# Two attention stages moved beside the last two scan units, and the scans' products, loads and outputs reordered

### What does this kernel compute?

```python
def ssm_layer(x, A_log, Dp, W_dbc, W_dt, b_dt):            # scan, over 750, 375, 187 steps
    A = -exp(A_log)
    delta, Bm, Cm = split(x @ W_dbc.T, [1, 65])
    delta = softplus(delta @ W_dt.T + b_dt)
    h = associative_scan(h -> exp(delta * A) * h + delta * x * Bm)
    return sum_n(h * Cm) + Dp * x
for i in range(3):
    x = ssm_layer(x, ...)
    if i < 2: x = mean of pairs of steps
h = x
h = h + attention(layernorm(h))   # q, k, v = (x @ Wqkv.T + bqkv); q, k normalized per head and scaled;
                                  # kv_mod = k k v moments, kv = k v moments; y = q q kv_mod + q kv + sum v, divided
h = h + experts(layernorm(h))     # softmax gate, top 2 of 16 experts, silu(x w1) * (x w2) @ w3
```

### Which lines change?

Rounds 0 and 1 of the attention are taken out of its loop, which now starts with t = 2: the first norm of quarters 0 and 1 and the projection, bias, norms and scales of quarter 0 are issued in `period(26)` and `period(27)`; the direct products of the first quarter's queries go to round 2; quarter 0's projection uses PSUM banks 6 and 7; the first norm's waits, the memsets of ones and the squares move with them. In the scans, TensorE sums the product before it sums the outputs of the unit before, the quadratic product follows the mixed one, GpSimd finishes softplus ahead of the outputs' addition at a phase's change, the C rows of unit 25 go out a period earlier, softplus rows are spread ahead of C rows, and the inputs from 6000 on and the later parameters are loaded in smaller pieces, one at a period. The buffers of query and key features change places. The functions that move out of `attention()` are the same as before.

```diff
 ROWS = {-2: [(None, 0), (None, 1)]}
 for _n in range(-1, UNITS - 1):
     ROWS[_n] = [(_n + 1, _n + 3 if _n + 3 < LAST else None)]
+    if _n == LAST - 3:
+        ROWS[_n].append((_n + 2, None))
     if _n == LAST - 2:
-        ROWS[_n].append((Z_OF + LAST, LAST + 1))
+        ROWS[_n] = [(Z_OF + LAST, LAST + 1)]
...
+                def z_row(m, row):
+                    w = unit(m)[2]
+                    after(sp, relu_a, m - 1)
                     for b in range(2):
-                        sp.dma_start(Ct[c_of % 2][64 * b:64 * b + 64, :, 0:w],
+                        sp.dma_start(St[m % 2][64 * b:64 * b + 64, 0:w],
+                                     rowsd[i, row + b:row + b + 1, 0:w].to_broadcast([64, w])).then_inc(s_d[m % 2], 16)
+
+                def c_rows(m):
+                    w = unit(m)[2]
+                    after(sp, hc_v, STATIC * (m - 1))
+                    for b in range(2):
+                        sp.dma_start(Ct[m % 2][64 * b:64 * b + 64, :, 0:w],
                                      rowsd[i:i + 1, 2 * b:2 * b + 2, 0:w].to_broadcast([64, STATIC, w]))\
-                            .then_inc(c_d[c_of % 2], 16)
+                            .then_inc(c_d[m % 2], 16)
+
+                if c_of == 0:
+                    c_rows(c_of)
...
-                if k in (1, 2, 3):
-                    load(k + 3)
-                elif k == 4:
+                if k == 1:
+                    load(4)
+                elif 3 <= k < 11:
+                    load(k + 2)
+                elif k == 11:
                     sp.wait_ge(zeroed, 1)
-                    for dst, src in later:
-                        sp.dma_start(dst, src).then_inc(later_in, 16)
+                if 11 <= k < 11 + len(later):
+                    dst, src = later[k - 11]
+                    sp.dma_start(dst, src).then_inc(later_in, 16)
...
-                    ranks_and_quadratic(NP - 1)
+                    ranks(NP - 1)
+                    quadratic(NP - 1)
                     mixed(n + 1)
                     picks(NP - 1)
                 if q in (1, 2):
                     pe.wait_ge(dec_v, p * DECV + (3, 8)[q - 1])
                 for e in range(EVENT_AT[n], EVENT_AT[n + 1]):
                     rows(e)
+                if nxt and not new:
+                    summed(n + 1)
                 if old is not None:
                     sums(old, 0)
-                if k == 1:
-                    weighted_b(n + 1, 0)
-                if nxt and not new:
-                    summed(n + 1)
                 if q == 0:
                     pe.wait_ge(hc_v, STATIC * n + 1)
                     extreme_rows(p, pairs[1]).then_inc(dec_p, 1)
...
                     extremes_row(s)
                     extremes_spread(s)
                     bounds_transposed(s)
-                    ranks_and_quadratic(s)
+                    ranks(s)
+                    quadratic(s)
                     picks(s)
                     pe.wait_ge(dec_v, s * DECV + DECV)
-                if nxt and q != 0 and k != 1:
+                if n == LAST:
+
+                    pe.wait_ge(later_in, LATER)
+                    pe.wait_ge(rw_a, len(EVENTS))
+                    pe.wait_ge(xa_g, LAST)
+                    pe.wait_ge(more_g, MG[NP - 1])
+                    first_center(0)
+                    first_variance(0)
+                if nxt and q != 0:
                     weighted_b(n + 1, 0)
+                if n == LAST:
+                    project_qkv(0, 0)
+                    project_qkv(0, 1)
+                elif n == LAST + 1:
+                    project_qkv(0, 2)
+                    project_qkv(0, 3)
+                    first_center(1)
+                    first_variance(1)
                 if old is not None:
                     sums(old, 1)
                 if q == 0:
                     extremes_row(p)
                     weighted_b(n + 1, 0)
                 elif q == 1:
-                    ranks_and_quadratic(p)
+                    ranks(p)
                 if k == 0:
                     extremes_row(NP - 1)
                 elif n + 2 < UNITS:
-                    if last_of(n) is not None:
-                        sums(n, 0)
                     mixed(n + 2)
+                if q == 1:
+                    quadratic(p)
                 if last_of(n) is not None:
+                    sums(n, 0)
...
+                if n == LAST:
+                    first_squares(0)
+                    first_deviation(0)
+                elif n == LAST + 1:
+                    qk_squares(0)
+                    first_squares(1)
+                    qk_norms(0)
+                    first_deviation(1)
+                    k_linear(0)
...
-                for t in range(PERIODS):
+                act.wait_ge(xa_g, UNITS)
+                act.wait_ge(more_g, MG[NP])
+                q_linear(0)
+                for t in range(2, PERIODS):
...
-                if q == 2:
-                    ranked_and_quadratic(p)
-                if n == 0:
+                if n in (0, LAST):
                     recur(n, 0)
                 if nxt and k != 1:
                     product(n + 1)
                 if q == 1:
                     lowest(p)
+                elif q == 2:
+                    ranked_and_quadratic(p)
                 elif k == 1:
                     lowest(NP - 1)
                 if here:
-                    if n:
+                    if n not in (0, LAST):
                         recur(n, 0)
+                    if n == LAST + 1:
+                        v.wait_ge(later_in, LATER)
+                        qkv_bias(0, 0)
+                        qkv_bias(0, 1)
                     load(n, 1)
                 if q == 1:
                     smallest_delta(p)
...
                     smallest_delta(NP - 1)
                 if here:
                     read(n, 0)
+                if n == LAST + 1:
+                    qkv_bias(0, 2)
+                    qkv_bias(0, 3)
                 if k == 1:
                     classes(NP - 1)
                 elif nxt:
...
                     ranked_and_quadratic(NP - 1)
                 if nxt and k != 1:
                     output(n + 1)
+                if n == LAST:
+                    first_normalized(0)
                 if here:
                     read(n, 1)
                 if q == 0:
...
                     ranked_and_quadratic(s)
                     picks(s)
                 if n + 1 == UNITS:
+                    qk_sums(0)
                     last_add()
+                    qk_scale(0)
+                    first_normalized(1)
...
+                    if att in EARLY:
+                        q_products(att)
...
-                    if qkvs in EARLY:
-                        q_products(qkvs)
...
-                if n > 0 and n >= LAST - 2:
+                new = n > 0 and last_of(n - 1) is not None
+                if n >= LAST - 1:
                     add(n - 1)
-                    if last_of(n - 1) is not None:
+                    if new:
                         more_slots(last_of(n - 1))
                 if 0 <= n + 1 < UNITS:
                     softplus(n + 1)
+                if n < LAST - 1 and new:
+                    add(n - 1)
+                    more_slots(last_of(n - 1))
+                if 0 <= n + 1 < UNITS:
                     inputs(n + 1)
-                if 0 < n < LAST - 2:
+                if 0 < n < LAST - 1 and not new:
                     add(n - 1)
-                    if last_of(n - 1) is not None:
-                        more_slots(last_of(n - 1))
-                if n + 1 == UNITS:
+                if n == LAST:
+                    ones()
+                elif n + 1 == UNITS:
                     first_part(n)
```

More of the change, by code:

```diff
@@ L385, in spread_rows @@
                 c_of, s_of = EVENTS[k]
[L386 to L395, removed]
-                    for b in range(2):
-                        sp.dma_start(Ct[c_of % 2][64 * b:64 * b + 64, :, 0:w],
-                                     rowsd[i:i + 1, 2 * b:2 * b + 2, 0:w].to_broadcast([64, STATIC, w]))\
-                            .then_inc(c_d[c_of % 2], 16)
+                def z_row(m, row):
+                    w = unit(m)[2]
+                    after(sp, relu_a, m - 1)
+                    for b in range(2):
+                        sp.dma_start(St[m % 2][64 * b:64 * b + 64, 0:w],
[5 more added lines that the diff above has]
+                        sp.dma_start(Ct[m % 2][64 * b:64 * b + 64, :, 0:w],
+                                     rowsd[i:i + 1, 2 * b:2 * b + 2, 0:w].to_broadcast([64, STATIC, w]))\
+                            .then_inc(c_d[m % 2], 16)
+                if c_of == 0:
+                    c_rows(c_of)
+                if c_of is not None and c_of >= Z_OF:
+                    z_row(c_of - Z_OF, 0)
+                if s_of is not None:
+                    z_row(s_of, 4)
+                if c_of is not None and 0 < c_of < Z_OF:
+                    c_rows(c_of)
             load(0)
```

(213 more changed lines are left out.)

248 lines of the change are left out of this document (25 added, 223 removed).

### What does the profiler show before the change?

One profiled execution on the slowest core, in us unless ns is written; L12 is line 12 of the kernel. 1 busy time (PEld: TensorE's weight loads), 2 busy tenths in 40 slices (PEclk: granted clock), 3 DMA queues, 4 the chain that ended last, 5 costly groups with the idle time before them and its releaser, 6 DMA issues.

```text
span 835.0 us, 11071 instructions
## 1 busy us (share of the span) xinstructions
PE 728.1 (87%) x3474; PEld 360.5 (43%) x3474; DVE 549.6 (66%) x859; ACT 426.2 (51%) x761; POOL 440.1 (53%) x402
## 2 busy tenths in 40 slices
PE   5778898989899894745998888878999999999997
PEld 2334444545445452412776666742333333333332
DVE  3477899998889896475458888849354444454443
ACT  2767587868676873512354554443334433344332
POOL 1457668686868575723555555523344444443441
PEclk9989999999999997666999999999999999999999
DMA  3475443424344432132000000072584443444400
GB/s 129 139 225 154 105 120 91 133 80 113 94 114 112 112 96 76 37 88 52 2 1 1 3 3 4 3 147 59 122 178 95 90 88 85 89 100 99 105 1 19
DMA packets 29233, 70.19 MB, mean 84 GB/s; under 512 B 4387, under 2 KB 20079, under 8 KB 28527
## 3 DMA queue, kind: packets, MB, share of 16 engines
q1 hardware_dynamic: 28863, 68.77, 33.7%
q10 hardware_dynamic: 304, 0.63, 0.2%
HBM read 66.96 MB, written 2.43 MB: 83 GB/s over the span
## 4 chain that ended last, share of the span: by engine, by line
PE 44%; DVE 8%; ACT 2%; issue 1%; DVEq 0%; ACTq 0%
PE pair L818 21%; PE pair L839 11%; PE pair L721 4%; PE pair L704 3%; PE pair L753 2%; DVE big L1420 1%; PE pair L768 1%; PE pair L740 1%; PE pair L762 1%; PE pair L685 1%; DVE big L1425 0%; ACT big L1100 0%; DVE big L1438 0%; DVE big L1728 0%; DVE big L1475 0%
## 5 line engine op out<-in xcount | busy, mean ns | idle before, releaser
L1583 DVE TENSOR_TENSOR hidden<-pair,tmp 128x502 f32<-128x502 f32 (+1 forms) x192 | 121.6, 675 | 129.4 <-PE pair L818 104.9
L1702 POOL TENSOR_TENSOR hidden<-xs,big 128x502 f32<-128x502 f32 (+1 forms) x96 | 111.9, 1167 | 167.4 <-PE pair L818 146.8
L1153 ACT ACTIVATE tmp<-pair 128x502 f32<-128x502 f32 (+1 forms) x192 | 102.5, 586 | 157.2 <-PE pair L818 157.2
L1728 POOL TENSOR_TENSOR big<-big 94x512 f32<-94x512 f32 (+3 forms) x120 | 89.7, 781 | 78.0 <-DVE big L1485 71.2
L818 PE MATMUL pair<-xs,w 64*128 64x502 f32 (+1 forms) x384 | 107.4, 636 | 0.5 <-DVE big L1517 0.5
L818 PE MATMUL pair<-hidden,w 64*128 64x502 f32 (+1 forms) x384 | 98.3, 588 | 3.1 <-DVE hidden L1583 3.0
L1293 DVE TENSOR_TENSOR_SCAN pair<-tmp,pair 128x750 f32<-128x750 f32 (+1 forms) x56 | 95.9, 1713 | 0.3
L839 PE MATMUL pair<-hidden,w 128*64 128x502 f32 (+1 forms) x384 | 91.1, 596 | 0.0
L463 PE MATMUL pair<-big,work 128*128 128x512 f32 x112 | 65.6, 669 | 7.6 <-DVE work L1305 4.3
L1605 POOL TENSOR_TENSOR big<-big,work 128x750 f32<-128x750 f32 (+1 forms) x28 | 45.6, 1629 | 46.9 <-ACT big L896 46.6
L818 PEld LDWEIGHTS pair<-hidden,w 64*128 64x128 f32 x384 | 37.0, 188 | 49.8 <-issue 44.8
(11 more groups left out here) (185 smaller groups left out, 1281.4 us busy)
## 6 DMA issues: line engine op xcount, KB each, us to landing
big<-dispatched SPq DMA_DIRECT2D x40, 502.0 KB, 6.6
spread<-rowsd SPq DMA_DIRECT2D x48, 375.0 KB, 5.7
spread<-rowsd SPq DMA_DIRECT2D x48, 187.5 KB, 3.3
big<-in_x SPq DMA_DIRECT2D x3, 1500.0 KB, 9.3
big<-dispatched SPq DMA_DIRECT2D x8, 498.0 KB, 5.8
spread<-rowsd SPq DMA_DIRECT2D x8, 374.0 KB, 4.9
w<-in_w SPq DMA_DIRECT2D x5, 512.0 KB, 7.0
big<-in_x SPq DMA_DIRECT2D x4, 375.0 KB, 3.8
```

The lines of the kernel that those rows point to most:

```text
L1153: act.activation(sT[i % 4][:, 0:w], bank[BANK1[i]][:, 0:w], ACT.Silu).then_inc(silu_a, 1)
L1583: v.tensor_tensor(hidT[i % 8][:, 0:hi - lo], bank[BANK2[i]][:, 0:hi - lo], sT[i % 4][:, 0:hi - lo], ALU.mult)\
L1702: pool.tensor_tensor(xw[e % 4][:, 0:hi - lo], xs[:, lo:hi], wx[:, e, 0:hi - lo], ALU.mult)\
L1728: ins = eng.tensor_tensor(dst[:, :, at:at + H * m].rearrange("p u (h d) -> p u h d", d=m), t[:, :, :, 0:m], t[:, :, :, k:D], ALU.mult)
```

### How fast was the old version?

| | |
|---|---|
| three runs, median (lowest to highest) | 845.51 us (843.44 to 848.17) |
| profiled execution, its time and its span | 837.19 us, 835.0 us |
| PE, DVE, ACT, POOL busy, share of the span | 87%, 66%, 51%, 53% |
| 40 to 160 us (scans): DVE busy, PEclk | 101.15 of 120 us, 0.96 |
| 160 to 290 us (scans): DVE busy, PEclk | 114.27 of 130 us, 0.97 |
| 310 to 330 us (units 24, 25): DVE busy, PEclk | 13.13 of 20 us, 0.83 |
| 330 to 345 us: DVE busy, PEclk | 6.63 of 15 us, 0.50 |
| 345 to 360 us (units 26, 27): DVE busy, PEclk | 9.84 of 15 us, 0.81 |
| 360 to 375 us: DVE busy, PE busy, PEclk | 9.32, 6.04 of 15 us, 0.53 |
| 375 to 390 us (attention begins): DVE busy, PE busy, PEclk | 5.93, 7.83 of 15 us, 0.61 |
| 390 to 420 us: PE busy, PEclk | 25.41 of 30 us, 0.92 |
| single operations of rounds 0 to 2 on DVE: normalizing (L1450), bias (L1465), sums of squares (L1475, L1477), scales (L1484 to L1486) | 0.56; 0.57; 1.23 and 0.30; 0.30, 0.70 and 0.70 us |

### Did it help?

The kernel now needs 3.8% less time.

The changed kernel takes 812.16 us (808.87 to 813.43) against 844.48 us before: a ratio of 0.9617, 95% interval 0.9554 to 0.9679, or 32.3 us. Its profiled execution took 812.87 us with a span of 810.7 us. The longer executions of the old kernel had a lower granted clock: of fourteen more, the three at 838.1 to 841.5 us had a mean of 0.947 to 0.951, the others, at 843.3 to 849.5 us, 0.935 to 0.943, and the profiled one 0.953. Where in the kernel the other 8 us lie no trace shows.

What follows compares the result with a forecast made beforehand. It took VectorE, with gaps from TensorE's products, to bound the scans, and a dependent chain the attention's start. 18 less 10 gives 8; 8 + 7 + 8 = 23 us off 845.5: 822 us, 808 to 836.

Steps and rivals of the forecast that it cites:

- The chain removed: Start of the attention, unit 27's addition to round 2's squares' sums: 30.8 us shrink to 12.9, about 18 us off.
- The cost of what was moved: Beside units 26 and 27 and in round 2: 4.4 us VectorE work, 3 us TensorE waiting, 3 us lower clock; 10 us.
- The reordered scans: Scans: 7 us from GpSimd's softplus and the last phase's row, plus 8 us from fewer VectorE waits for products.
- GpSimd's softplus ahead of an addition and the earlier row of the last phase: Late scans: waits of 5.6 us before unit 25 and 6.8 us on ScalarE shrink; about 7 us gained together.
- The products: Scans: earlier sums and mixed products give back a third of VectorE's 24.9 us of waits for products, 8 us.
- The loads: Input and parameter loads: no gain counted; smaller loads with later outputs cost 4 us more in the slower case.
- The way it could have ended slower: Unit 27's scans: TensorE's and ScalarE's in-order queues stall on the attention's chain, 18 us; 850 us in all; slower 0.04.

### Why was the prediction right, and where its terms were off?

Half of the gain is the dependent chain at the start of the attention, which the change takes off the path; the other half is the scans. With the two filling rounds put back behind the scans and all else left as changed, the kernel took 828.42 us: 16.3 us of the 32.3 us are the moved rounds, 16.1 us the reordered scans. 822 us was forecast (808 to 836) and 812.16 us measured. Both halves were in the sum with the right mechanism for the first; the total fell short because the cost of what was moved was put too high, and the second half came out near its forecast by luck.

- **The chain removed.** 30.8 us between unit 27's addition and the squares' sum of round 2 were to shrink to 12.9, a gain of 18 us. The trace has 12.1, a gain of 18.7. The sum over the operations that remain was right one by one: the projection 5.11 for 5.45, the query products 2.99 for 3.61.
- **The cost of what was moved: the step that was mis-sized.** 10 us were set against the 18: 4.4 us of VectorE's work ahead of the addition, 3 us because TensorE waits for ScalarE between centering and variance, and 3 us of lower clock in round 2. The first two, 7.4 us, came to 4.1: so much later did the addition end than with the rounds put back. VectorE's moved work was 4.0 us, about as forecast, but 1.0 us of it fell into a wait for C rows; and the wait on ScalarE was there, but 1.4 us long, and it held up VectorE's moved normalizing and not unit 27's second product. The third came to 2.2 us against the kernel before: round 2, from the squares' sum to the residual, took 19.5 us instead of 17.3. By the traces 18.7 less 6.3 leaves about 12 us for the moved rounds, where 8 were forecast. The run with the rounds put back says 16.3 us, by its trace since its clock stayed at the lower level until after 395 us, deep into round 2, which in the kernel before began at full clock; that was in no term.
- **The reordered scans, 15 us forecast, 16.1 measured.** That the total came near is luck, since its parts were off. Put back one at a time in the changed kernel, the order of the rows cost 5.9 us, the loads 5.7, GpSimd's order 4.0 and TensorE's order of products 2.3. They add up to 17.9, which the runs' spread does not tell from 16.1.
  - GpSimd's softplus ahead of an addition and the earlier row of the last phase were given 7 us together; the runs have 9.9. Of these about 1.3 is unit 0's C rows, which the forecast had left out, and with GpSimd's old order 4.1 us were lost by unit 24 already, ahead of the wait before unit 25 that the forecast counted.
  - The products were given 8 us, a third of VectorE's waits for TensorE. Those waits did fall, from 24.0 to 9.3 us, but behind the first units VectorE then waited 8.2 us for C rows (by which it reads a unit out), where it had waited 1.9, and 3.4 us for softplus. With the old order of products alone VectorE waited 17.5 us for TensorE and 6.7 us for the others, the scans ended 1.0 us earlier in the trace, and the kernel took 814.45 us against 812.16, in overlapping ranges: the 8 us are not there.
  - The loads were given nothing, or a cost. In the old kernel the queue of SyncE issued fifteen small loads one behind the other while rows that were needed next lay ready, and VectorE stood 3.9 us for unit 3's C rows and then 2.9 us for a product ahead of unit 4. With those loads alone issued at once again, unit 4 started 5.0 us later and the kernel took 815.93 us.
- **The way it could have ended slower**, TensorE and ScalarE stalling unit 27 by 18 us, did not come: the cost beside the units was 4.1 us. The smaller loads and GpSimd's later outputs, feared to cost 4 us more, did not: without them the kernel took 5.7 and 4.0 us longer.
- **Open.** The last 3 us or so of what was given back were lost where the granted clock dips twice behind round 2 (2.7 of 3.0 us). The traces of four of the five other kernels that keep the moved rounds have the same two dips, some 62 and 147 us behind the addition; the fifth, with GpSimd's old order, has neither, nor has the kernel before, and the kernel with the rounds put back has one, later. So the moved rounds may have a part in them, which is not shown. How much of the 16.3 us is the order of work and how much the clock, which stays low for a different time in each kernel, was not separated either; by the traces it is some 12 to 4. 8 of the 32.3 us lie outside the two profiled executions. And the exchange of the query and key buffers stayed in all six experiments, so it was not tried by itself.

### What carries over to other kernels?

Where one stage ends and the next starts as a chain over several engines, sum the chain from the end of the one to the first point at which the pipeline runs full, take off what must remain, and charge the moved work by the engine through which the path beside it runs: its own time there and what it makes that engine wait, less the waits that it fills (here 4.0 and 1.4 less 1.0 us on VectorE, 4.4 us, with 4.1 measured). Do not count a wait in full because its releaser gets faster: look at which releaser comes next, since 8.2 us less waiting for TensorE's products came with 6.7 us more for C rows and softplus, and were worth 2.3 us in overlapping ranges. And read the queue that issues the transfers as an engine of its own: loads that nobody needs yet belong one by one behind what the next unit waits for, not in a burst ahead of it.

### What did the runs show of the hardware?

Issuing is not free. With the old loads put back, fifteen loads took SyncE's queue from 62.6 to 70.8 us, 0.39 to 0.60 us for each, while the rows that VectorE needed next lay ready from 65.5 us; then the small write of the rows, issued at 70.9 us, let the next step go only at 74.8 us, where the same step in the changed kernel went 2.1 us after its write (65.16 to 67.27 us). The Trainium skill, on the page "DMA: Bandwidth & Descriptors", section "Issuing engines are not separate DMA queues", calls the time that a sequencer needs to initiate a transfer usually small beside the transfer. For one load here it is a quarter: in the kernel before, the floor table's load of 8 KB took 0.43 us to issue and landed 1.7 us after issue. In a row of fifteen it adds up: with the parameter loads alone issued at once, the rows that mattered were taken 3.2 us after they lay ready.

The granted clock can stay at its lower level (0.50, 1.2 GHz) while TensorE is busy: with the rounds put back it was 0.50 from 380 to 390 us with TensorE busy all of the 10 us, after 15 us (365 to 380) in which it had been busy 5.6 us. In the kernel before, the stretch from 395 to 400 us had 1.00 with TensorE busy 4.29 of 5 us, after 5 us at 0.50 in which it had been busy 2.87. The cost of such a chain is therefore not only its own length but also the first products behind it: the first 24 products of the query features with the moments took 3.78 us with the rounds put back and 2.14 us in the kernel before.
